# Values projected once and spread by transfers; gate weights over main memory; items attended in two banks by turns

### Which function is being tuned?

```python
# per item: x 128 tokens x 128, ctx 77 keys x 128, 16 heads of 8
qp = (layernorm(x) @ w_q + b_q)                 # 16 heads
kp, vp = split(ctx @ w_kv + b_kv)
attn = softmax(einsum('bhqd,bhkd->bhqk', qp, kp) * SCALE)
x = x + einsum('bhqk,bhkd->bhqd', attn, vp) @ w_out + b_out
xf = layernorm(x)
g = sigmoid(xf @ gate_w.T)                      # 16 experts, the best 4 kept
combine = topk_normalised(g, 4)
hin, vin = einsum('td,edh->eth', xf, e_win), einsum('td,edh->eth', xf, e_vin)
h = silu(hin) * vin * combine.T[:, :, None]
x = x + einsum('eth,ehd->td', h, e_wout) + (silu(xf @ ws_in) * (xf @ vs_in)) @ ws_out
```

### What does the change do?

Values: the projection gives each item's 77 keys once, two items in one bank; ScalarE copies them out, and six transfers for a set of items put them where their heads' rows are, into a `vz` that GpSimd has set to zero. Gate weights: one transpose for a group, a copy, a write to main memory, and reads that repeat each expert's row over 64 partitions into `cw`; the weight is multiplied onto the product of silu and value. Items 2, 4 and 6 are attended in the bank `acc_ps`, the others in `pv_ps`. The four lists are ordered anew.

```diff
+VALUES = ((0, 2), (2, NB))
+CW_READS = ((0, 1), (1, 2), (2, 4), (4, 8))
+PLACES = [(l, t, max(KEYS * l - TILE * t, 0), max(TILE * t - KEYS * l, 0),
+           min(KEYS * l + KEYS, TILE * t + TILE) - max(KEYS * l, TILE * t))
+          for l in range(QUART) for t in range(3) if max(KEYS * l, TILE * t) < min(KEYS * l + KEYS, TILE * t + TILE)]
...
 PE_ORDER = """
-spread_comb:14 hidden:15 turn_sum:8 spread_comb:15 hidden:16 down:9 spread_comb:16 down:10 down:11
+turn_ffn:1 score:15 shifted:18 shifted:19 attend:5 turn_max:7 shifted:20 gate:0 attend:6
+shifted:21 shifted:22 hidden:0 shifted:23 project_out:5 project_out:6 attend:7 turn_comb:0 hidden:1
+project_out:7 turn_ffn:2 down:0 hidden:2 hidden:3 turn_ffn:3 hidden:4 gate:1 hidden:5
+down:1 down:2 hidden:6 hidden:7 turn_comb:1 down:3 hidden:8 hidden:9 down:4
...
+            def spread_values(g):
+                sp.wait_ge(zero_set, 1)
+                a, b = VALUES[g]
+                sp.wait_ge(v_ok, b // 2)
+                for l, t, row, key, rows in PLACES:
+                    sp.dma_start(vz[row:row + rows, a:b, t, QD * l:QD * l + QD],
+                                 v_s[key:key + rows, a:b, QD * l:QD * l + QD]).then_inc(v_in_ok[g], 16)
...
             spread_keys(0)
+            spread_values(0)
             spread_queries(0)
...
             load_weights(win_f, win_d, win_in, 0)
             spread_keys(3)
+            spread_values(1)
             spread_queries(3)
             load_weights(win_f, win_d, win_in, 1)
...
+            for g in range(NG):
+                sp.wait_ge(combT_ok, g + 1)
+                sp.dma_start(spread_d[g].rearrange("e n t -> n e t"), combT[:, g, :]).then_inc(cw_out[g], 16)
+                sp.wait_ge(cw_out[g], 16)
+                for i, (k0, k1) in enumerate(CW_READS):
+                    if g:
+                        sp.wait_ge(gw_ok, k1)
+                    for e in range(2):
+                        rows = spread_d[g].rearrange("(k e) n t -> e k (n t)", e=2)[e:e + 1, k0:k1, :]
+                        sp.dma_start(cw[HID * e:HID * e + HID, k0:k1, :], rows.to_broadcast([HID, k1 - k0, FT])).then_inc(cw_in[g][i], 16)
...
-                pool.memset(cT[:, :, 2 * QK:], 0.0).then_inc(pad_set, 1)
+                pool.memset(vz[:, :, :, :], 0.0).then_inc(zero_set, 1)
...
-            def preset_comb(n):
...
+            def values(j):
+                act.wait_ge(v_mm, j + 1)
+                nc.scalar.copy(v_s[:, 2 * j:2 * j + 2, :], acc_ps[0:KEYS, 0:2 * D].rearrange("p (n d) -> p n d", n=2)).then_inc(v_ok, 1)
...
-            def values(n):
-                dve.wait_ge(v_mm, n + 1)
-                dve.wait_ge(mask_in, 16)
-                dve.tensor_tensor(vz[:, n], v_bank(n)[:, 0:3 * D].rearrange("p (b u c) -> p b u c", b=3, u=QUART),
-                                  head_mask.unsqueeze(2).to_broadcast([128, 3, QUART, QD]), ALU.mult).then_inc(vz_ok, 1)
...
-                dve.wait_ge(comb_ok, g + 1)
-                dve.tensor_copy(comb_parts[:, n, 0, :], comb[:, n, :]).then_inc(parts_ok, 1)
-                dve.wait_ge(parts_ok, 2 * g + 1)
-                dve.tensor_tensor(comb_parts[:, n, 1, :], comb[:, n, :], comb_parts[:, n, 0, :].bitcast(F32), ALU.subtract).then_inc(parts_ok, 1)
...
-            def weigh(q):
-                s = q % TBUF
-                dve.wait_ge(c_mm, among(q, ROUTED))
-                if q >= TBUF:
-                    dve.wait_ge(hv_ok, q - TBUF + 1)
-                dve.tensor_tensor(ga[:, s, :], (ga if q < SILU_FROM else th)[:, s, :], hin_bank(q), ALU.mult).then_inc(gw_ok, 1)
...
+            def weigh(q):
+                s = q % HBUF
+                dve.wait_ge(hv_ok, q + 1)
+                wait_weights(dve, q)
+                dve.tensor_tensor(hid[:, s, :], hid[:, s, :], cw[:, TILE_OF[q], :], ALU.mult).then_inc(gw_ok, 1)
...
-                for b in range(3):
-                    c = QK * i + TILE * b
-                    last = pe.matmul(v_bank(n)[:, D * b:D * b + D], cT[:, j % 2, c:c + TILE], wv_s, start=True, stop=True)
+                for i in range(2):
+                    last = pe.matmul(acc_ps[0:KEYS, D * i:D * i + D], cT[:, j % 2, KEYS * i:KEYS * i + KEYS], wv_s, start=True, stop=True)
...
             def attend(n):
...
-                pe.wait_ge(vz_ok, n + 1)
+                pe.wait_ge(v_in_ok[0 if n < VALUES[0][1] else 1], 16 * len(PLACES))
...
-                    pe.wait_ge(x2_ok, n)
+                    pe.wait_ge(x2_ok, n - 1)
...
-            def spread_comb(q):
-                k = TILE_OF[q]
-                wait_activated(pe, q)
-                pe.wait_ge(combT_ok, q // HT + 1)
-                pe.wait_ge(pick_ok, 1)
-                pe.matmul(hin_bank(q), pick[:, 128 * k:128 * k + 128], combT[:, q // HT, :], start=True, stop=True).then_inc(c_mm, 1)
```

More of the change, by code:

```diff
@@ L80 @@
-hidden:17 down_tokens:16 down:12 down:13 down:14 down:15 down_tokens:17 turn_sum:17
+warm:9 turn_k:0 warm:10 warm:11 project_k:0 project_k_direct:0 warm:12 warm:13 warm:14
+turn_q:0 warm:15 project_v:0 project_q_direct:0 project_q:0 turn_k:1 output_bias:0 project_k:1 project_v:1
+score:0 score:1 turn_q:1 project_q:1 turn_max:0 shifted:0 shifted:1 score:2 turn_k:2
+shifted:2 project_v:2 project_k:2 score:3 attend:0 turn_max:1 turn_k:3 shifted:3 project_v:3
+project_k:3 shifted:4 turn_q:2 shifted:5 score:4 project_out:0 project_q:2 score:5 attend:1
@@ L81 @@
+project_out:7 turn_ffn:2 down:0 hidden:2 hidden:3 turn_ffn:3 hidden:4 gate:1 hidden:5
+down:1 down:2 hidden:6 hidden:7 turn_comb:1 down:3 hidden:8 hidden:9 down:4
+hidden:10 down:5 hidden:11 down:6 down:7 hidden:12 down:8 hidden:13 hidden:14
+hidden:15 hidden:16 turn_sum:8 hidden:17 down:9 down:10 down:11 down:12 down_tokens:16
+down:13 down:14 down:15 down_tokens:17 turn_sum:17
 """
 ACT_ORDER = """
-turned_k:0 high_k:0 high_k_direct:0 turned_q:0 high_q_direct:0 high_q:0 turned_k:1 high_k:1 maxima:0
@@ L85 @@
[L85 to L91, removed]
@@ new lines @@
+values:1 norm1:2 norm1:3 turned_q:1 high_q:1 maxima:0 expo:0 expo:1 turned_k:2
+expo:2 values:2 high_k:2 maxima:1 turned_k:3 norm1:4 norm1:5 expo:3 high_k:3
+turned_q:2 expo:4 expo:5 high_q:2 values:3 maxima:2 expo:6 expo:7 expo:8
+maxima:3 norm1:6 norm1:7 expo:9 turned_q:3 expo:10 expo:11 maxima:4 high_q:3
+norm2:0 norm2:1 expo:12 expo:13 ffn_in:0 expo:14 maxima:5 split_high:0 expo:15
+expo:16 norm2:2 norm2:3 maxima:6 expo:17 ffn_in:1 expo:18 expo:19 split_high:1
+expo:20 gate_exp:0 maxima:7 split_high:2 expo:21 expo:22 tanh:0 expo:23 comb_turned:0
@@ L101 @@
[L101 to L106, removed]
@@ L113 @@
[L113 to L117, removed]
+preset:0 stats1:0 stats1:1 mean1:0 mean1:1 norm1:0 low_k:0 norm1:1 low_k_direct:0
@@ new lines @@
+bias_rows:0 keys:0 stats1:2 stats1:3 mean1:2 mean1:3 low_q_direct:0 low_q:0 low_k:1
+maximum:0 output_bias:0 maximum:1 low_q:1 maximum:2 stats1:4 stats1:5 mean1:4 mean1:5
+stats1:6 maximum:3 mean1:6 low_k:2 one_over:0 stats1:7 normalise:0 mean1:7 low_k:3
+maximum:4 residual1:0 stats2:0 low_q:2 mean2:0 maximum:5 one_over:1 maximum:6 normalise:1
+maximum:7 residual1:1 stats2:1 mean2:1 maximum:8 maximum:9 maximum:10 low_q:3 one_over:2
+normalise:2 one_over:3 normalise:3 maximum:11 residual1:2 residual1:3 stats2:2 stats2:3 mean2:2
@@ new lines @@
+mean2:3 maximum:12 one_over:4 maximum:13 normalise:4 maximum:14 residual1:4 stats2:4 maximum:15
+mean2:4 one_over:5 normalise:5 gate_value:0 gate_top:0 gate_top:1 gate_top:2 gate_top:3 one_over:6
+gate_best:0 normalise:6 gate_rest:0 gate_rest:1 gate_rest:2 gate_rest:3 gate_comb:0 gated:0 residual1:5
+residual1:6 stats2:5 stats2:6 mean2:5 mean2:6 times_value:0 one_over:7 normalise:7 residual1:7
+stats2:7 gated:1 mean2:7 times_value:1 gated:2 times_value:2 weigh:1 weigh:2 gate_value:1
+gate_top:4 gate_top:5 gate_top:6 gate_top:7 gate_best:1 times_value:3 gate_rest:4 gate_rest:5 weigh:3
@@ L118 @@
+gate_rest:6 gate_rest:7 times_value:4 gate_comb:1 weigh:4 times_value:5 times_value:6 times_value:7 weigh:5
+weigh:6 weigh:7 times_value:8 weigh:8 times_value:9 times_value:10 weigh:9 times_value:11 weigh:10
+times_value:12 weigh:11 weigh:12 times_value:13 times_value:14 times_value:15 times_value:16 residual2:8 weigh:13
+weigh:14 weigh:15 weigh:16 low:14 low:15 times_value:17 residual2:17
 """
 POOL_ORDER = """
-preset_pool:0 scale1:0 preset_comb:0 keys:1 scale1:1 with_bias:0 scale1:2 scale1:3 keys:2
@@ L122 @@
-with_bias:1 keys:3 keys:4 keys:5 scale2:0 keys:6 keys:7 ffn_in_low:0 split_low:0
-scale2:1 split_low:1 split_low:2 ffn_in_low:1 scale2:2 low:0 scale2:3 ffn_in_low:2 low:1
-ffn_in_low:3 low:2 low:3 low:4 low:5 low:6 low:7 low:8 low:9
+preset_tails:0 preset_pool:0 scale1:0 scale1:1 keys:1 with_bias:0 scale1:2 keys:2 keys:3
+keys:4 keys:5 scale1:3 scale2:0 with_bias:1 keys:6 keys:7 ffn_in_low:0 scale2:1
+split_low:0 ffn_in_low:1 split_low:1 split_low:2 scale2:2 low:0 scale2:3 ffn_in_low:2 ffn_in_low:3
@@ L125 @@
+low:1 low:2 low:3 low:4 low:5 low:6 low:7 low:8 low:9
 low:10 low:11 low:12 low:13
@@ L230, in build @@
```

(60 more changed lines are left out.)

135 lines of the change are left out of this document (62 added, 73 removed).

### What does the profiler show before the change?

The page is one execution under the profiler, slowest core; times in us unless marked ns, Lnnn a source line. Parts: engine busy times, 40 slices in busy tenths (PEclk is TensorE's granted clock), DMA queues, the critical chain, the costliest instruction groups (busy, mean ns, idle before and its releaser), DMA issues. The chain is left out here.

```text
span 109.1 us, 2616 instructions; the slowest of 8 cores (108.4 to 109.2 us)
## 1 busy us (share of the span) xinstructions
PE 100.0 (92%) x932; PEld 82.7 (76%) x932; DVE 78.4 (72%) x188; ACT 62.4 (57%) x123; POOL 60.4 (55%) x70
## 2 busy tenths in 40 slices
PE   6999599998899988999998979999989999999990
PEld 6999478787688867879877638778677888888870
DVE  5546998786998669697898852899991766979111
ACT  0434717976477688799586255965566283546020
POOL 5370742689999898795910477074748185404000
PEclk9999999999999999999999999999999999999999
DMA  2536028144187879000000000000000000030003
GB/s 63 108 80 119 6 73 190 51 121 87 33 173 194 195 170 293 18 0 6 0 0 6 0 3 0 0 0 0 0 6 0 0 0 0 0 96 0 0 0 96
DMA packets 7844, 5.96 MB, mean 55 GB/s; under 512 B 1073, under 2 KB 7065, under 8 KB 7833
## 3 DMA queue, kind: packets, MB, share of 16 engines
q1 hardware_dynamic: 7236, 5.47, 20.1%
q10 hardware_dynamic: 597, 0.35, 1.7%
HBM read 3.08 MB, written 0.52 MB: 33 GB/s over the span
## 5 line engine op out<-in xcount | busy, mean ns | idle before, releaser
L467 POOL TENSOR_TENSOR hid_lo<-hid,hid_hi 128x512 fp32r<-128x512 f32 x14 | 18.1, 1303 | 21.6 <-ACT hid_hi L592 21.6
L333 POOL TENSOR_TENSOR kz<-qk_in,mask_s 112x1232 fp32r<-112x1232 f32 x7 | 15.7, 2261 | 4.6 <-DMA qk_in<-qk_part 4.6
L539 ACT ACTIVATE pT<-exp_ps 128x512 f32<-128x512 f32 (+1 forms) x24 | 13.4, 593 | 3.9 <-PE exp_ps L884 3.9
L669 DVE TENSOR_REDUCE mx<-score_ps 128x8 f32<-128x616 f32 x16 | 12.8, 798 | 1.9 <-PE score_ps L863 1.3
L592 ACT CAST hid_hi<-hid 128x512 fp32r<-128x512 f32 x16 | 9.9, 620 | 6.6 <-DVE hid L750 4.1
L884 PE MATMUL exp_ps<-qk_in,kz 112*128 112x128 f32 (+1 forms) x96 | 12.4, 265 | 0.0
L884 PEld LDWEIGHTS exp_ps<-qk_in,kz 112*128 112x128 f32 (+1 forms) x96 | 10.4, 169 | 2.2 <-issue 1.2
L675 DVE RECIPROCAL rden<-pv_ps 128x128 f32<-128x128 f32 x8 | 7.6, 954 | 4.4 <-PE pv_ps L899 4.4
L863 PE MATMUL score_ps<-kz,qk_in 96*128 96x308 f32 x32 | 8.3, 340 | 2.6 <-DVE qk_in L635 1.5
L779 PE MATMUL score_ps<-warm_s 128*128 128x128 f32 x34 | 7.5, 396 | 1.0 <-POOL warm_s L409 1.0
L779 PEld LDWEIGHTS score_ps<-warm_s 128*128 128x128 f32 x34 | 6.8, 298 | 1.1 <-POOL warm_s L409 1.0
(11 more groups left out here) (177 smaller groups left out, 261.5 us busy)
## 6 DMA issues: line engine op xcount, KB each, us to landing
qk_in<-qk_part SPq DMA_DIRECT2D x9, 128.0 KB, 3.3
qk_in<-qk_part SPq DMA_DIRECT2D x9, 77.0 KB, 2.9
win_f<-in_win SPq DMA_DIRECT2D x2, 288.0 KB, 4.3
vin_f<-in_vin SPq DMA_DIRECT2D x2, 288.0 KB, 5.7
wout_f<-in_wout SPq DMA_DIRECT2D x2, 288.0 KB, 6.0
x_s<-in_x SPq DMA_DIRECT2D x2, 128.0 KB, 2.7
x_s<-in_x SPq DMA_DIRECT2D x1, 256.0 KB, 4.5
out<-win_f SPq DMA_DIRECT2D x1, 256.0 KB, 2.3
```

What stands on the lines that cost most here:

```text
L333: return eng.tensor_tensor(kz[:, n % 4, :, :].rearrange("p u (l k) -> p u l k", l=QUART), qk_in[:, j, :, 2 * TOK + KEYS * i:2 * TOK + KEYS ...
L467: pool.tensor_tensor(hid_lo[:, s, :], hid[:, s, :], hid_hi[:, s, :].bitcast(F32), ALU.subtract).then_inc(pool_lo_ok, 1)
L539: act.activation(pT[rows, n % 2, 4 * c:4 * c + 4, :], exp_bank(i)[rows, :].rearrange("p (t q) -> p t q", t=4), ACT.Exp, scale=SCALE).then_ ...
L669: dve.tensor_reduce(mx[:, n, 8 * h:8 * h + 8].rearrange("p (u l) -> p u l", u=2), score_ps.rearrange("p (u c) -> p u c", u=2)[:, :, 0:QUAR ...
```

### How long did it take before?

| what | value |
|---|---|
| median of 3 runs | 110.92 us (110.91 to 111.25) |
| the profiled execution's own time | 111.17 us |
| its span, slowest core | 109.1 us |
| TensorE busy, matmuls | 100.0 us (92%) |
| TensorE weight loads | 82.7 us (76%) |
| VectorE busy | 78.4 us (72%) |
| ScalarE busy | 62.4 us (57%) |
| GpSimd busy | 60.4 us (55%) |
| data moved by transfers | 5.96 MB in 7844 packets |

### What was predicted before the run?

The prediction took TensorE to bound the second half and no engine to be full in the attention half. It summed 110.9 - 3.5 - 0.5 - 1.5 + 0.8 = 106.2 us, range 103.8 to 109.4.

### Faster or slower?

The kernel now needs 7.3% more time.

| | median, us | ratio to the kernel before (95% interval) |
|---|---|---|
| before | 111.05 | |
| changed | 119.3 (118.85 to 120.88, 4 runs) | 1.073 (1.069 to 1.077) |

The kernel became 7.3% slower, outside the range. The profiled execution took 119.14 us, with a span of 117.3 us on core 1.

What follows compares the result with a forecast made beforehand.

Steps and rivals of the forecast that it cites:

- 16 matmuls that spread the gate weights: Second half, bound by TensorE: taking out these matmuls, one for each routed piece, at 0.22 us each saves 3.5 us.
- the shorter turning of the weights: Second half: eight transposes become two and a wait on the split on VectorE goes, saving 0.5 us.
- the round trip of the weights over main memory: Second half: a write and a read, about 5 us, mostly covered by some five hidden pieces ahead of the first product needing weights.
- the 0.8 us charged for all transfers: Whole kernel: cost added for the 12 small value spreads and the gate weights' write and read, most of it covered.
- less projecting, less masking and two banks: Attention half: 2.0 us off TensorE, 4.4 us off VectorE and items starting earlier; only 1.5 us of all this counted.
- no engine was full there: Attention half: TensorE 11.12 and VectorE 10.09 of 12 us, so work taken away comes back only in part.
- strongest way to slower: Attention and first hidden pieces wait 6 us as 128-byte value pieces clog the queue; near 112.5 us, chance of slower 0.09.

### Why was the prediction wrong?

The prediction was 106.2 us (103.8 to 109.4) for a kernel that takes 119.3 us. Its sum is judged step by step.

**Second half: 16 matmuls that spread the gate weights, 0.22 us each, give 3.5 us; the shorter turning of the weights 0.5 us; the round trip of the weights over main memory lies within the 0.8 us charged for all transfers.** Held in the main. With the gate weights' part alone, values and attention as before, the kernel took 107.25 us against 110.92, a gain of 3.7 us where these terms sum to 3.2. TensorE bounded that half before and after (11.62 of 12 us from 74 to 86 us before, 11.63 with this part alone), so work taken off it came back in full. VectorE waited for the weights for 2.0 us in all, beside a TensorE that stayed busy. In the whole change the half gave less: 2.1 us from the end of the last attention matmuls to the end of the span (49.6 to 47.5 us), where with this part alone it was 3.3 us.

**Attention half: less projecting, less masking and two banks give 1.5 us.** This is the step that failed, in sign and size: values, banks and their order cost 12.0 us (119.3 against 107.25). The last attention matmuls (`attend`) ended at 69.8 us of the span, where they ended at 59.6 us before and at 58.9 us with the gate weights alone. The step counted what left the engines, and TensorE's and VectorE's work was not what held this half: with two thirds of the projecting matmuls and all masking passes gone it grew by 10.2 us. The prediction did notice that no engine was full there, and drew from it only that a gain would come back in part, not that later data, a later place in a list or a lower clock would count in full.

**The value transfers share the 0.8 us with the round trip, so they cost next to nothing.** This failed too. They were also the prediction's strongest way to slower, at 6 us, laid to small pieces that clog the queue, with a chance of 0.09 for slower. The queue was the right place and the pieces the wrong reason: each of the twelve transfers holds SyncE's issuer for 0.79 to 0.99 us, 10.8 us in all, and cut to one row they still held it for 8.1 us, and the kernel took 117.88 us. With twelve such transfers added to the kernel with the gate weights' part alone, nobody using their data, it took 119.8 us instead of 107.25. The sum also read the key spreads' row (77 KB, 2.9 us) for the query spreads, which are of 128 KB and land in 3.3 us; nothing in it hangs on that.

The Trainium skill, "DMA: Bandwidth & Descriptors", section "Issuing engines are not separate DMA queues", says that the sequencer's time to start a transfer "is usually small relative to the DMA itself". The query spreads agree: three are issued in 1.86 us, and one lands 3.5 us after its issue (median). For the value transfers no row has the landing; what weighs is that their starts add up to 10.8 us in one queue.

**The clock was not in the sum at all.** In the changed kernel TensorE was busy for 4.67 us between 12 and 20 us, where it was busy for 6.39 us with the gate weights alone, and its granted clock fell to 0.50, the 1.2 GHz level, for two stretches of some 8.8 us each, the first from about 17.6 us on; eight matmuls of the exponents took 1.97 us there against 1.11 us in the kernel with the gate weights alone. With 45 matmuls on zeros put into the waits the clock was 0.993 or more in the profiled execution and the kernel took 114.85 us instead of 119.3. And in the kernel with the gate weights' part alone, leaving out 16 projecting matmuls cost 1.7 us, 108.98 against 107.25 us, at a clock of 0.946 to 0.968. So the work that the prediction booked as a gain was also what kept the clock up. The Trainium skill, "TensorE: Matmul & The Clock Gate", section "What's actually happening", says that "the default state is throttled, and activity releases the throttle". The kernel with the zero matmuls agrees with it, 0.993 or more against 0.880 to 0.941.

**The main cause** is the attention half as it was rewritten, values by transfers, two banks and new lists: it grew by 10.2 us, and against the kernel with the gate weights' part alone it costs 12.0 us. The largest piece of it that was measured is TensorE's clock, 4.4 us, which fell because that half no longer keeps TensorE at work. Three pieces were measured by undoing them:

- the clock: 4.4 us (119.3 to 114.85, with the zero matmuls);
- item 5's add behind the gate stages, which holds the bank of item 7: 1.7 us (114.85 to 113.10 us, with the zero matmuls in place), and the last attention matmuls end 1.5 us earlier;
- ten of the twelve transfers gone and the rest one row each: 1.9 us (119.3 to 117.39), of which an unknown part is clock. With the clock held by the zero matmuls the same edit gave 114.85 to 113.2 us, and the last attention matmuls end 1.5 us earlier too.

The last two sizes are rough, as the intervals overlap, and no kernel has both edits, so they need not add up.

**What stays open.** With clock and item 5 mended some 113 us are left, and 107.25 is the mark. Between the slowest cores of these two kernels' profiled executions 4.5 us of the difference in span lie ahead of the end of the last attention matmuls (63.4 against 58.9 us) and 2.5 us behind it (48.8 against 46.3 us). The first part is not told apart: the time of the zero matmuls themselves, the transfers' issuing, and the rest of the new order. In the second VectorE waits 1.0 us for the gate weights' reads and TensorE, busy for 9.65 of 12 us, stands behind it; a faster core of the same execution has neither, so the round trip that the sum called mostly covered is not covered on every core. That lists written around late values keep their waits when the values come early is the reading that fits both 12.6 us (transfers added to early lists) and 1.9 us (transfers taken from late lists). A trace bears it out in one place: with two value transfers left of twelve, the queue still stood for 6.1 us for the last pair's queries, which the new lists make at 41.55 us and the old ones made at 31.76 us. No run kept the changed kernel's values and gave them the old lists, so it is argued and not shown.

### What carries over to other kernels?

Price a new transfer by what it holds back: read the issue time in the queue's timeline, add it to every request behind, and follow the first of these that an engine's list meets; a value transfer cost 0.8 to 1.0 us of a shared queue here, and 0.6 to 0.8 us even with one row. Then look whether the lists ask for late data for their own reasons. Before work is taken off TensorE in a stretch where it isn't full, look at the granted clock and the pauses there: the removed matmuls may be what keeps it at 2.4 GHz, and a few matmuls on zeros in the pauses are a cheap test (45 of them gave back 4.4 us). Judge a half that no engine fills by its milestones, the end of the last `attend` here, not by busy shares: TensorE's share from 34 to 46 us hardly moved (10.99 to 10.61 us) while its granted clock fell from 1.00 to 0.65.

### What did the runs show of the hardware?

Less work on TensorE can take more time: 16 matmuls fewer, 1.7 us more, as above.

The issue time of a transfer goes with its shape. On SyncE's queue a value transfer of up to 77 rows took 0.79 to 0.99 us, one row of the same 0.62 and 0.73 us on average in the two sets, a context load 0.60 us and one of the first weight loads 0.35 us.

Small VectorE operations can stretch to the end of a GpSimd operation. In the changed kernel, on the timeline (start, us, engine):

```profile
59.50 2.66 POOL L490 TENSOR_TENSOR vin_lo<-vin_f,vin_hi 128x1152 fp32r<-128x1152 f32 x1 [1.29 <-ACT vin_hi L584]
...
60.78 1.43 DVE L730 TENSOR_SCALAR gden<-gexp 128x64 f32<-128x64 f32 x1 [0.24 <-ACT gexp L598]
...
62.61 2.66 POOL L490 TENSOR_TENSOR wout_lo<-wout_f,wout_hi 128x1152 fp32r<-128x1152 f32 x1 [0.45 <-ACT wout_hi L584]
...
64.18 1.12 DVE L741 COPY topw<-top 128x16 f32<-128x16 f32 x1
```

The first VectorE line ends at 62.21 us and the GpSimd line above it at 62.16; the second at 65.30 and 65.27. The same two operations take 0.19 us and 0.11 us at their shortest in the kernel before. The Trainium skill, "SBUF — State Buffer", section "SBUF: two separate sides", has VectorE and GpSimd share a pair of ports, which one of them holds for a whole instruction, against certain VectorE operations; the ends that fall together agree with it.

The product with the gate weight went from an operand in PSUM to one in SBUF. Its median stayed at 0.69 us, and its longest instance went from 0.69 to 1.78 us.
